# A DLRM tower with a three-layer interaction network: the first chunk made on chip, a reordered ramp, a stacked last tile, paced lookups and weights in eight pieces

**Profiler page.** How to read it: one execution, slowest core, us unless ns; L and a number is a source line. 1 busy time by engine, 2 the same in 40 slices (tenths; PEclk the granted TensorE clock), 3 DMA queues, 4 the chain that set the end, 5 groups by cost and what they waited for, 6 DMA issues and landing times.

```text
span 368.9 us, 5454 instructions; the slowest of 8 cores (364.8 to 368.9 us)
## 1 busy us (share of the span) xinstructions
PE 323.0 (88%) x1884; PEld 293.7 (80%) x1884; DVE 231.5 (63%) x198; ACT 154.8 (42%) x266; POOL 276.5 (75%) x214
## 2 busy tenths in 40 slices
PE   0006478599999999999999999999999999999997
PEld 0005357499999999999999999999999999999985
DVE  1002263676777868686868686868686886868510
ACT  0021051427272727272727272727272636354313
POOL 2776046756989898989898989898989693939630
PEclk9999579699999999999999999999999999999999
DMA  3169999999999998989799989998989899800000
GB/s 100 13 172 238 231 210 229 234 230 227 229 216 232 209 215 165 226 166 225 144 225 197 220 154 226 189 234 166 223 171 227 169 223 205 189 1 2 1 2 0
DMA packets 36962, 63.99 MB, mean 173 GB/s; under 512 B 22299, under 2 KB 25980, under 8 KB 36806
## 3 DMA queue, kind: packets, MB, share of 16 engines
q1 hardware_dynamic: 33506, 59.49, 73.4%
q10 hardware_dynamic: 868, 3.48, 3.5%
q0 software_dynamic: 2560, 0.66, 3.0%
HBM read 62.58 MB, written 1.03 MB: 172 GB/s over the span
## 4 chain that ended last, share of the span: by engine, by line
PE 81%; DMA 11%; POOL 3%; issue 3%; SPq 1%; ACT 0%; DVE 0%; DVEq 0%
PE z L523 18%; PE z L513 11%; PE z L530 10%; PE z_odd L523 9%; PE z_even L523 9%; PE z_even L530 5%; PE z_odd L530 5%; PE z L542 5%; DMA xh<-x_rows 4%; DMA x_rows<-emb 3%; PE z_even L542 3%; PE z_odd L542 2%; POOL emb L329 2%; DMA emb<-in_table_dram,rows_sb 2%; DMA ids_sb<-in_ids_dram 2%
## 5 line engine op out<-in xcount | busy, mean ns | idle before, releaser
L346 POOL TENSOR_TENSOR low<-prod,high 128x768 fp32r<-128x768 f32 (+1 forms) x128 | 197.0, 1559 | 55.7 <-ACT high L415 54.8
L415 ACT ACTIVATE high<-prod 128x768 fp32r<-128x768 f32 (+1 forms) x128 | 91.2, 734 | 90.8 <-DVE prod L474 90.3
L474 DVE TENSOR_TENSOR prod<-xh,xk 128x1280 f32<-128x1280 f32 x64 | 92.0, 1482 | 35.4 <-ACT xk L368 30.2
L523 PE MATMUL z<-prod,w_whole 128*128 128x256 f32 x320 | 82.6, 390 | 8.4 <-ACT direct L368 5.8
L329 POOL DMA_INDIRECT emb<-in_table_dram,rows_sb x80 | 77.8, 972 | 15.4 <-issue 12.3
L523 PEld LDWEIGHTS z<-prod,w_whole 128*128 128x128 f32 x320 | 57.8, 196 | 14.6 <-ACT direct L368 6.0
L513 PE MATMUL z<-prod,w_sb 117*128 117x256 f32 (+1 forms) x224 | 55.8, 391 | 8.2 <-DVE prod L474 8.2
L474 DVE TENSOR_TENSOR prod<-xh,xk_odd 128x1280 f32<-128x1280 f32 x32 | 46.3, 1484 | 14.7 <-POOL low L346 7.4
L530 PE MATMUL z<-high,w_high 128*128 128x256 f32 x160 | 54.1, 363 | 0.0
L474 DVE TENSOR_TENSOR prod<-xh,xk_even 128x1280 f32<-128x1280 f32 x32 | 46.5, 1485 | 10.6 <-POOL low L346 7.4
L513 PEld LDWEIGHTS z<-prod,w_sb 117*128 117x128 f32 (+1 forms) x224 | 41.9, 197 | 13.6 <-issue 8.6
(11 more groups left out here) (63 smaller groups left out, 332.9 us busy)
## 6 DMA issues: line engine op xcount, KB each, us to landing
xh<-x_rows SPq DMA_DIRECT2D x128, 320.0 KB, 10.0
pair<-x_rows SPq DMA_DIRECT2D x48, 273.0 KB
x_three<-x_rows SPq DMA_DIRECT2D x48, 39.0 KB
emb<-in_table_dram,rows_sb POOLq DMA_INDIRECT x80, 7.8
xh<-in_w_dram ACTq DMA_DIRECT2D x2, 640.0 KB, 8.3
w_whole<-in_w_dram ACTq DMA_DIRECT2D x1, 1280.0 KB, 17.9
wt_sb<-in_W_top_dram SPq DMA_DIRECT2D x2, 512.0 KB, 14.2
x_rows<-emb SPq DMA_DIRECT2D x16, 32.0 KB, 2.9
```

The lines of the kernel that those rows point to most:

```text
L346: pool.tensor_tensor(low_sub(s), prod_sub(s), high_sub(s).bitcast(F32), ALU.subtract).then_inc(s_low, 1)
L415: act.activation(high_sub(s), prod_sub(s), ACT.Copy).then_inc(s_high, 1)
L474: dve.tensor_tensor(prod_tiles(n), one, other.unsqueeze(1).broadcast_to([rows, many, W]), ALU.mult).then_inc(s_prod, 1)
L523: pe.matmul(acc, w_whole[:, whole_at(g.layer, g.part) + at, :], prod_tiles(n)[:, SPLIT[g.part] + at, :], start=first, stop=False)
```

**Old kernel.**

| what | before |
|---|---|
| time, median of 3 runs | 371.07 us (370.59 to 371.87) |
| the profiled execution | 370.71 us, its span 368.9 us |
| TensorE matmul busy | 323.0 us (88%) |
| GpSimd busy | 276.5 us (75%) |
| VectorE / ScalarE busy | 231.5 us (63%) / 154.8 us (42%) |
| chain that ended last | PE 81%; DMA 11%; POOL 3%; issue 3% |

**Computes.**

```python
e = jnp.stack([tbl_0[ids[:, 0]], ..., tbl_38[ids[:, 38]]], axis=1)   # B x 39 x 16
x0 = xk = e
for idx, (W, b) in enumerate([(w0, b0), (w1, b1), (w2, b2)]):        # 128 outputs each
    z = jax.nn.relu(jnp.einsum('bhd,bkd,hks->bsd', x0, xk, W) + b[None, :, None])
    if idx != 2:
        xk = z[:, :64, :]; direct.append(z[:, 64:, :])
    else:
        direct.append(z)
z = jnp.sum(jnp.concatenate(direct, axis=1), axis=-1)                # B x 256
h = jnp.maximum(jnp.concatenate([z, dense_ctx], axis=1) @ W_top1 + b_top1, 0.0)
h = jnp.maximum(h @ W_top2 + b_top2, 0.0)
y = h @ W_top3
```

**Patch.**

- Chunk 0 no longer goes through HBM. VectorE places each looked-up row in the columns of its batch row, five matmuls with a selection matrix gather it to field rows, and further matmuls spread it to the tiles of layer 0 and, through ten copies of ScalarE, to the four `xh` slots.
- The weights are loaded by SyncE in eight pieces, two under way at a time; layer 2's are split after chunk 0's layer 1.
- Fifteen lookups (before: twenty) come ahead of GpSimd's first low; the second five wait for the landing of the one two before, the third five for that of the one before. After each of the first sixteen lows comes one lookup.
- The last tile of a layer, whose lower half was zero, holds the same 64 rows in both halves. Its `high` is zero above and rounded below, so GpSimd's one subtraction leaves the whole product above and the low part below; two matmuls take the place of three.
- In each group the split tiles are now the last ones. Two groups of layer 2 of chunk 0 are put ahead of layer 0 of chunk 2. The last network's weights are loaded late, into freed slots.

```diff
-GATHER_FIRST = 4
-WARM = 16
+GATHER_FIRST = 15
+UNDER_WAY = [LOOKUPS, 2, 1]
+GATHER_EACH = 16
+WARM = 24
+BRIDGE = 20
...
+        if c == 1:
+            order += [Group(2, 0, part) for part in range(2)] + after + [Group(2, 0, part) for part in range(2, PARTS)]
+        else:
+            order += after + [Group(2, c - 1, part) for part in range(PARTS if c else 0)]
...
# SyncE
+            sp.wait_ge(s_first[0], 16)
+            load_stage(0, 0)
+            sp.wait_ge(s_w0, 32)
+            load_stage(0, 1)
+            sp.wait_ge(s_stage[0][0], 16)
+            load_whole(0, 0)
+            sp.wait_ge(s_stage[0][1], 3 * 16)
+            load_whole(0, 1)
...
+            sp.wait_ge(s_stage[1][1], 3 * 16)
+            load_whole(1, 1)
...
-            store_x0(0)
-            for c in range(AHEAD):
+            store_x0(1)
+            for c in range(1, AHEAD):
                 load_pair0(c)
-                store_x0(c + 1)
+                sp.wait_ge(s_x0col, 1)
...
                 for part in range(PARTS):
+                    if part == PARTS // 2:
+                        store_x0(c + 1)
                     load_xh(c, part)
...
# GpSimd
-                for n in range(some.start, min(some.stop, GATHER_FIRST * LOOKUPS)):
+                for n in range(some.start, min(some.stop, GATHER_FIRST)):
+                    if n >= LOOKUPS:
+                        pool.wait_ge(s_first[n - UNDER_WAY[n // LOOKUPS]], 16)
                     look_up(n)
-            at = GATHER_FIRST * LOOKUPS
+            at = GATHER_FIRST
             for s in range(len(SUBS)):
                 pool.wait_ge(s_high, s + 1)
+                if s == 0:
+                    pool.wait_ge(s_fillps, FILLS)
+                    pool.wait_ge(s_hzero, 1)
...
                 pool.tensor_tensor(low_sub(s), prod_sub(s), high_sub(s).bitcast(F32), ALU.subtract).then_inc(s_low, 1)
-                if at < N_LOOKUPS and s % (2 * PARTS) < LOOKUPS:
+                if at < N_LOOKUPS and (s < GATHER_EACH or s % (2 * PARTS) < LOOKUPS):
                     look_up(at)
                     at += 1
...
# ScalarE
-                    act.activation(high_sub(s), prod_sub(s), ACT.Copy).then_inc(s_high, 1)
+                    both = SPLIT[g.part] - is_stacked(g.part)
+                    if is_stacked(g.part):
+                        act.activation(high_sub(s)[HALF:P, both, :], prod_sub(s)[HALF:P, both, :], ACT.Copy)
+                    act.activation(high_sub(s)[:, 0:both, :], prod_sub(s)[:, 0:both, :], ACT.Copy).then_inc(s_high, 1)
...
# VectorE
+            def place(n):
+                rows = P if n < LOOKUPS - 1 else RW * lookups(0)[-1][1]
+                dve.wait_ge(s_first[n], 16)
+                dve.tensor_tensor(placed[0:rows, n, :].rearrange("p (b d) -> p b d", d=D),
+                                  emb[0:rows, n, :].unsqueeze(1).broadcast_to([rows, RW, D]),
+                                  own_row[0:rows].unsqueeze(2).broadcast_to([rows, RW, D]), ALU.mult
+                                  ).then_inc(s_placed, 1)
...
# TensorE
-                for at in range(SPLIT[g.part]):
+                for at in range(SPLIT[g.part] - is_stacked(g.part)):
                     for w in (w_high, w_low):
...
+                if is_stacked(g.part):
+                    mm = pe.matmul(z_of(g.layer, g.chunk), w_low[:, split_at(g.layer, g.part) + at, :],
+                                   low_sub(s)[:, at, :], start=False, stop=True)
...
+            def fill(i):
+                for at in range(2):
+                    t = 2 * i + at
+                    mm = spread(fill_ps[FILL_BANK[i]][:, at * W:(at + 1) * W], pick_xh[:, t * P:(t + 1) * P])
+                mm.then_inc(s_fillps, 1)
...
+            for n in range(LOOKUPS):
+                pe.wait_ge(s_placed, n + 1)
+                rows = P if n < LOOKUPS - 1 else RW * lookups(0)[-1][1]
+                mm = pe.matmul(z1[0:PAIRED, 0:W], sel_sb[0:rows, SEL0 - n * STEP:SEL0 - n * STEP + PAIRED],
+                               placed[0:rows, n, :], start=n == 0, stop=n == LOOKUPS - 1)
...
```

More of the change, by code:

```diff
@@ L56 @@
 WHOLES = TK - SPLITS
-SPLIT_TILES = [(layer, part * GT + at) for layer in (1, 2) for part in range(PARTS) for at in range(SPLIT[part])]
-WHOLE_TILES = [(layer, part * GT + at) for layer in (1, 2) for part in range(PARTS) for at in range(SPLIT[part], GT)]
+SPLIT_TILES = [(layer, (part + 1) * GT - SPLIT[part] + at) for layer in (1, 2) for part in range(PARTS) for at in range(SPLIT[part])]
+WHOLE_TILES = [(layer, part * GT + at) for layer in (1, 2) for part in range(PARTS) for at in range(GT - SPLIT[part])]
 PRODS = 5
@@ L80, in lookups @@
     return [(f0, min(STEP, FIELDS - f0)) for f0 in range(0, FIELDS, STEP)]
+SEL0 = STEP * LOOKUPS
+SEL_W = HALF + FIELDS + SEL0
+PICK_W = FIELDS + (JT - 1) * T0 + T0 - 1
+PAIRED = HALF + FIELDS
+SEL_PARTS = 7
 def sequence():
@@ L167, in build @@
         dense_t = sb("dense_t", [D, ROWS])
[L168 to L173, removed]
+        top_at = (CHUNKS * PARTS) % SLOTS
+        top = [xh[:, top_at + i].rearrange("p t w -> p (t w)") for i in range(3)]
+        wt1_sb = top[0][:, 0:2 * H1].rearrange("p (k m) -> p k m", m=H1)
+        wt1d_sb = top[1][0:D, 0:H1]
+        wt2_sb = top[2][:, 0:M1 * H2].rearrange("p (k m) -> p k m", m=H2)
+        ident = sb("ident", [P, P])
+        sel_sb = sb("sel_sb", [P, SEL_W + PICK_W + RW])
+        x0_two = sb("x0_two", [PAIRED, W], F32R)
+        h1 = pair0[:, 0, 0:M1, :]
+        h2 = pair0[:, 0, M1:M1 + M2, :]
+        y_sb = pair0[0:1, 1, 0, :]
+        own_row = sel_sb[:, SEL_W + PICK_W:]
         bias_sb = small_sb[:, 0:3]
@@ L183, in build @@
                  .rearrange("p (t s) -> p t s", s=S) for i in range(PIECES)]
+        placed = xh[:, PARTS]
+        picks = low[0:PAIRED].rearrange("p s t w -> p (s t w)")
+        pick_xh, pick_pair = picks[:, 0:TK * P], picks[:, TK * P:TK * P + (T0 + 1) * ROWS0]
         w0_swapped = prod[:, PRODS - 1].rearrange("p t w -> p (t w)")[:, 0:T0 * S].rearrange("p (t s) -> p t s", s=S)
[L186 to L189, removed]
+        z0, z1, x0_ps, xk1 = bank("z0"), bank("z1"), bank("x0_ps"), bank("xk1")
+        late = ctx.enter_context(nc.psum_tensor("z2_xk2", [P, 4 * 512], F32))
+        z2 = [late[:, i * 512:(i + 1) * 512] for i in range(2)]
+        xk2 = [late[:, i * 512:(i + 1) * 512] for i in range(2, 4)]
+        fill_ps = [b[:, 0:2 * W] for b in (x0_ps, z1, xk1, z2[0], z2[1], xk2[0], xk2[1])]
+        FILL_BANK = [0, 1, 2, 3, 4, 5, 6, 0, 3, 4]
+        FIRST_FILLS = 3
+        first_pairs = late[0:ROWS0, 0:T0 * W].rearrange("p (t w) -> p t w", w=W)
         h1_ps = [b[:, 0:ROWS] for b in (z0, z1, xk1, x0_ps)]
@@ L197, in build @@
         s_w0 = sem("w0_loaded")
-        s_stage = [sem(f"w_stage_loaded{i}") for i in range(PIECES)]
-        s_whole = sem("w_whole_loaded")
+        s_stage = [[sem(f"w_stage_loaded{i}_{part}") for part in range(2)] for i in range(PIECES)]
+        s_whole = [[sem(f"w_whole_loaded{layer}_{part}") for part in range(2)] for layer in (1, 2)]
+        s_ident = sem("identity_made")
+        s_selzero = sem("sel_zeroed")
+        s_sel = sem("sel_made")
+        s_pick = sem("pair_picks_ready")
+        s_pickxh = sem("xh_picks_ready")
+        s_first = [sem(f"looked_up0_{n}") for n in range(GATHER_FIRST)]
+        s_placed = sem("lookups_placed")
+        s_x0col = sem("x0_columns")
+        s_x0high = sem("x0_high_ready")
+        s_x0low = sem("x0_low_ready")
+        s_spread = sem("first_pairs_spread")
+        s_three0 = sem("first_x0_three_ready")
+        s_fillps = sem("xh_spread")
+        s_fill = sem("xh_filled")
         s_small = sem("small_loaded")
@@ L237, in xh_slot, with halves, xh_loads, loads_of @@
             return (c * PARTS + part) % SLOTS
-        def xh_loads(c):
-            return 2 * 16 * (c // AHEAD + 1)
+        def halves(part):
+            many = GT - is_stacked(part)
+            pieces = [(0, 0, 2 * part * GT, GT), (HALF, 0, (2 * part + 1) * GT, many)]
+            return pieces + [(HALF, many, 2 * part * GT + many, 1)] * (many < GT)
+        def xh_loads(c, part):
+            return 16 * len(halves(part)) * (c // AHEAD + (c % AHEAD > 0))
+        def loads_of(c):
+            return (c + 1) // 2
         def z_of(layer, c):
@@ L249, in prod_sub @@
         def prod_sub(s):
-            many = SPLIT[GROUPS[SUBS[s]].part]
-            return prod[:, SUBS[s] % PRODS, 0:many, :]
+            return prod[:, SUBS[s] % PRODS, GT - SPLIT[GROUPS[SUBS[s]].part]:GT, :]
         def high_sub(s):
-            return high[:, s % HIGHS, 0:SPLIT[GROUPS[SUBS[s]].part], :]
+            part = GROUPS[SUBS[s]].part
+            first = MAX_SPLIT + 1 - SPLIT[part] if is_stacked(part) else 0
+            return high[:, s % HIGHS, first:first + SPLIT[part], :]
         def low_sub(s):
@@ L265, in _, with load_stage, load_whole @@
                 sp.dma_start(ids_sb[:, :, some], ids[:, :, some]).then_inc(s_ids[i], 16)
-            def store_x0(c):
```

(143 more changed lines are left out.)

86 lines of the change are left out of this document (52 added, 34 removed).

**Estimate beforehand.** The prediction took GpSimd's queue of lookups and lows to bound the ramp and TensorE to bound the kernel after it: 371.1 - 16 (ramp) - 3.8 (fewer matmuls) = 351 us, range 340 to 361.

**Outcome.** Change in run time: -2.8%.

The changed kernel takes 359.85 us (median of 4 runs, 359.08 to 361.14), the kernel before 370.83 us on the same chips: a ratio of 0.972, with a 95% interval of 0.969 to 0.975. It is 11.0 us faster.

What follows compares the result with a forecast made beforehand.

Steps and rivals of the forecast that it cites:

- The bound named: End of the ramp: GpSimd ends last, with all fifteen lookups ahead of its first low; a gain of 16 us.
- the ten paced lookups: GpSimd's queue before its first low: 3.3 us a landing, 25 us in all, first low near 40 us.
- these transfers fit under the rest: Ramp: chunk 1's transfers, from about 26 us, fit under GpSimd's work; no time was added for them.
- The second term: GpSimd's sixteen lows, a lookup behind each: 5.4 us a pair, 43 us in all, ending near 83 us.
- from there TensorE bounds again: After GpSimd's sixteenth low, near 83 us: TensorE bounds the kernel and none of the 16 us gain is given back.
- The third term: Last tile of each four-group layer on TensorE: one matmul of 0.118 us fewer in 32 groups, 3.8 us saved.

**Why the prediction held, and where it was too high.**

The range was kept and the direction was right, but the likeliest time, 351 us, was 8.9 us too low: 19.8 us were to be gained and 11.0 were.

**The bound named was in the right place.** The forecast put the end of the ramp on GpSimd, with the lookups in its queue ahead of its first low, and not on TensorE, on which the first chunk now begins at 16.5 and not 42.2 us. The trace after has GpSimd 21.6 us in front of lookups, and TensorE 12.2 us in front of the first low.

**The term that was mis-sized most: the ten paced lookups, each of which waits for an earlier one's landing.** They were to take 25 us, 3.3 us a landing, from 15.6 us on, where the kernel before had its fifth lookup landed, and the first low was to come near 40 us. They took 33.5 us, from 11.1 to 44.7 us. Beside the small weight pieces a landing took 3.5 to 4.4 us, and the thirteenth lookup, beside the transfers of chunk 1, 9.47 us; the forecast had said that these transfers fit under the rest, and left out that the lookups run into them. The Trainium skill (DMA: Bandwidth & Descriptors, Queues, rings and completion order) says that each DMA engine serves the queues it has work for in turn, a packet at a time; the longer landings beside the chunk's transfers agree with that, and no run here isolates it. That the first low was only 4.7 us late is luck in part: the fifth lookup was issued at 8.7 us and not at the 13.2 us taken over from the slowest core of the kernel before (10.2 to 12.2 us on its others). On the slowest core the ids now land 2.3 us after their issue and not 5.8, with layer 0's weights behind them in SyncE's queue and no longer beside them in ScalarE's; no run isolates that.

**The second term: sixteen lows with sixteen lookups.** They were put at 43 us and took 46.0 (44.66 to 90.67), for GpSimd also waited 2.2 and 1.9 us for ScalarE's rounded products. So the sixteenth low ended 8.3 us earlier than before, and not 16.

**The step "from there TensorE bounds again".** It held in the main: from 60.2 to 120 us TensorE is busy but for 0.7 us, in which it waits twice for lows. What was taken for granted is that an earlier first low brings an earlier end. In a kernel with three of the fifteen early lookups moved behind the first lows, the first low came 16.7 us earlier, the sixteenth 9.4 us, and the kernel took 358.57 us, 1.3 us less. The 25th lookup had not moved (72.70 against 72.75 us), and neither had the store of chunk 4, which waits for it: VectorE waited for transfers where it had waited for lows.

**The third term: the stacked tile.** One matmul fewer in 32 groups was put at 3.8 us by its 0.118 us each. A kernel with the three matmuls put back, over all 128 rows, took 362.54 us: 2.7 us, the right mechanism and somewhat less. The three misses, 4.7, 3.0 and 1.1 us, are 8.8 of the 8.9 us.

**The main cause of the measured outcome.** Chunk 0, made on chip, lets TensorE start layer 0 at 16.5 and not 42.2 us, but most of that lead is lost again to GpSimd's queue of lookups. When layer 0 of chunk 1 starts, the lead of 25.7 us is down to 8.7 (50.6 against 59.3 us), and 12.2 of the 17.0 us lost are TensorE's wait for the first low. When layer 0 of chunk 4 starts it is 8.9 us (107.3 against 116.2), and the stacked tile adds 2.7 us from there to the end (250.0 against 252.7 us); by the medians the gain is 11.0 us, 2.7 by the stack and 8.3 by the ramp. No kernel here has chunk 0 alone put back to the way through HBM, so the ramp's share is read from the traces and not from a run.

That the queue of lookups, each waiting for a landing, is what held the gain down is measured core by core: with the waits between the lookups taken out, the first low on core 4 starts at 27.8 and the 25th lookup at 58.4 us and not 72.75, TensorE is idle 11.5 us of the first 110 and not 24.3, and that core's span is 343.3 us where the changed kernel's cores have 354.1 to 357.3. The whole kernel still took 359.48 us: on two cores ScalarE then began its part of chunk 0 at 25.7 and 23.4 us and not 13.7, and their spans were 357.4 and 354.5 us. Without the pacing six cores are thus 8 to 11 us faster, and two meet a hold-up that the paced kernel does not have; why ScalarE was held up stays open.

**Smaller pieces of the weights**, two under way at a time, are worth 4.1 us: issued all at once the kernel took 363.97 us. The lookups beside them then landed in 4.8 and 7.7 us and not 3.5 and 3.7, and chunk 1's store came at 26.8 and not 23.0 us.

**What to carry to other kernels.**

When one queue holds two kinds of work, follow both to their last consumer: moving the lows ahead moved the waits to the transfers, since the lookups behind them had not come earlier. A prefetch that is issued at just the rate at which it is used keeps any lag it starts with: five lookups fewer ahead of the first low cost 47.7 us over the kernel. And a start time read from the kernel before may move with the change: the lookups began 4.5 us earlier here. When one part is undone to price it, compare it with a form that costs nothing else; undone over 64 rows the stack seemed worth 30 us, and over 128 rows 2.7.

**What the runs showed of the hardware.**

- A pair of 64-row matmuls, or one, among 128-row ones slows TensorE: 96 of them in 64 places cost 27.0 us, 0.42 us a place, although they take 0.28 to 0.38 us in the trace, no more than their neighbours of 128 rows.
- A lookup of 128 rows of 64 bytes landed in 2.35 us on a quiet DMA (2.6 and 2.9 us in another kernel), in 3.5 to 4.4 us beside 320 KB weight pieces, in 4.8 to 7.7 us beside all of the weights at once, and in 7.1 to 9.5 us beside the transfers of chunk 1 (273 and up to 320 KB each).
- The granted clock falls behind the holes: 0.50 of full speed (1.2 of 2.4 GHz) from 38 to 50 us in the changed kernel, after TensorE had stood since 34.3 us, and full speed again from 52 us; 0.50 again from 58 to 64 us, after it had stood from 54.9 us.
- ScalarE stood 15.5 us on one core and 13.1 us on another, 12.8 and 10.4 us of that with its input ready, when fifteen lookups were issued without waits beside the weights; the other six cores did not show it.
